# Attention layer over small graphs on eight cores: scores by pairs, work moved to GpSimd, last store in halves

**Trace summary.** One profiled execution on the slowest core, in us unless ns is written; L12 is line 12 of the kernel. 1 busy time (PEld: TensorE's weight loads), 2 busy tenths in 40 slices (PEclk: granted clock), 3 DMA queues, 4 the chain that ended last, 5 costly groups with the idle time before them and its releaser, 6 DMA issues.

```text
span 108.3 us, 2906 instructions; the slowest of 8 cores (105.5 to 108.3 us)
## 1 busy us (share of the span) xinstructions
PE 99.9 (92%) x938; PEld 92.1 (85%) x938; DVE 78.3 (72%) x307; ACT 75.4 (70%) x245; POOL 35.6 (33%) x41
## 2 busy tenths in 40 slices
PE   4997958969999999999999998999999999999990
PEld 4976847867978888989898986989999999999990
DVE  0489568399989999998999985698469883015711
ACT  3153739399989999999777159977497993069500
POOL 3017708005895574800263150002894000000000
PEclk9999999999999999999999999999999999999999
DMA  2998999921001010110020201000000202000032
GB/s 62 212 259 73 231 301 260 287 73 43 10 19 37 18 35 13 44 36 13 7 49 7 54 4 48 0 0 6 0 0 3 97 8 95 0 0 0 0 101 99
DMA packets 8559, 7.05 MB, mean 65 GB/s; under 512 B 1632, under 2 KB 8288, under 8 KB 8544
## 3 DMA queue, kind: packets, MB, share of 16 engines
q1 hardware_dynamic: 8128, 6.47, 22.8%
q10 hardware_dynamic: 416, 0.39, 1.7%
HBM read 5.78 MB, written 1.08 MB: 63 GB/s over the span
## 4 chain that ended last, share of the span: by engine, by line
PE 72%; DMA 14%; SPq 5%; ACT 2%; DVE 2%; issue 2%; DVEq 0%
PE bank L1075 21%; PE bank L1056 19%; DMA mlp_raw<-in_w 14%; PE bank L988 6%; PE bank L1015 6%; PE bank L1003 4%; PE bank L893 4%; PE bank L921 4%; PE bank L974 4%; PE bank L927 2%; PE bank L1028 2%; SPq L252 1%; ACT L536 1%; PE bank L911 1%; SPq L249 1%
## 5 line engine op out<-in xcount | busy, mean ns | idle before, releaser
L443 ACT ACTIVATE pw<-pw,min_z 128x128 f32<-128x128 f32 x64 | 25.0, 395 | 3.5 <-DVE min_z L640 3.5
L730 DVE TENSOR_TENSOR h_lo<-h_sb,h_hi 128x256 fp32r<-128x256 f32 x32 | 15.0, 482 | 13.4 <-ACT h_sb L482 13.4
L1056 PE MATMUL bank<-n_hi,mlp_hi 128*128 128x256 f32 x64 | 18.8, 294 | 0.0
L1075 PE MATMUL bank<-mlp_hi,h_hi 128*128 128x256 f32 x64 | 18.0, 281 | 0.1
L1056 PE MATMUL bank<-n_lo,mlp_hi 128*128 128x256 f32 x64 | 18.0, 282 | 0.0
L1056 PE MATMUL bank<-n_hi,mlp_lo 128*128 128x256 f32 x64 | 18.0, 282 | 0.0
L1075 PE MATMUL bank<-mlp_hi,h_lo 128*128 128x256 f32 x64 | 17.9, 280 | 0.0
L1075 PE MATMUL bank<-mlp_lo,h_hi 128*128 128x256 f32 x64 | 17.9, 280 | 0.0
L640 DVE CUSTOM_DVE_ANT_0 pw<-bank,mask_add 128x128 f32<-128x128 f32 x64 | 14.5, 286 | 1.0 <-PE bank L974 0.4
L342 POOL TENSOR_TENSOR mlp_lo<-mlp_raw,mlp_hi 128x512 fp32r<-128x512 f32 x8 | 11.0, 1384 | 5.2 <-DVE mlp_hi L685 5.2
L1056 PEld LDWEIGHTS bank<-n_hi,mlp_hi 128*128 128x128 f32 x64 | 12.1, 189 | 0.4 <-issue 0.2
(11 more groups left out here) (82 smaller groups left out, 234.9 us busy)
## 6 DMA issues: line engine op xcount, KB each, us to landing
mlp_raw<-in_w SPq DMA_DIRECT2D x2, 1024.0 KB, 14.1
r_cols<-r_dram SPq DMA_DIRECT2D x32, 32.0 KB, 1.8
xs<-in_x SPq DMA_DIRECT2D x3, 256.0 KB, 9.8
out<-xs SPq DMA_DIRECT2D x3, 256.0 KB, 2.2
r_dram<-r_blocks SPq DMA_DIRECT2D x32, 1.0 KB
qkv_raw<-in_wk ACTq DMA_DIRECT2D x1, 256.0 KB, 4.8
qkv_raw<-in_wq SPq DMA_DIRECT2D x1, 256.0 KB, 5.5
qkv_raw<-in_wv SPq DMA_DIRECT2D x1, 256.0 KB, 6.7
```

The costliest lines, as they stand in the source:

```text
L443: nc.scalar.activation(pw[:, u, h, :], pw[:, u, h, :], ACT.Exp, bias=min_z[:, u, h:h + 1], scale=-1.0, accum_out=sums[:, g, h:h + 1]).then ...
L730: nc.vector.tensor_tensor(h_lo[:, n % HB, :], h_sb[:, n % 2, :], h_hi[:, n % HB, :].bitcast(FP32), ALU.subtract).then_inc(h_lo_done, 1)
L1056: mm = nc.tensor.matmul(up_ps(i, f), a[:, k, outs], b[:, i % 2, k, :], start=(n == 0), stop=(n == len(terms) - 1))
L1075: mm = nc.tensor.matmul(y_ps(i, j), a[:, n % HB, toks], b[:, f, :], start=(f == 0 and u == 0), stop=(f == FT - 1 and u == 2))
```

**Timings so far.**

- Time, median of 3 runs: 109.75 us (109.55 to 110.79)
- The profiled execution's own time: 110.12 us
- Its span on the slowest core: 108.3 us
- Busy there: TensorE (PE): 99.9 us, 92%
- VectorE (DVE): 78.3 us, 72%
- ScalarE (ACT): 75.4 us, 70%
- GpSimd (POOL): 35.6 us, 33%
- Chain that ended last: PE / DMA / the sync engine's DMA queue: 72% / 14% / 5%

**Task.**

```python
nx = layernorm(x, ln1_g, ln1_b)
q, k, v = nx @ Wq + bq, nx @ Wk + bk, nx @ Wv + bv      # split into 8 heads
scores = einsum('bqhd,bkhd->bhqk', q, k) / sqrt(32)
scores = where(adj, scores, -1e9)
out = einsum('bhqk,bkhd->bqhd', softmax(scores), v)
x = x + out @ Wo + bo
nx = layernorm(x, ln2_g, ln2_b)
return x + gelu(nx @ W1 + b1) @ W2 + b2
```

**Modification.** Scores are computed for both graphs of a pair in one step, into whole banks 2 to 5. The rounding of the MLP weights, the second norm of all pairs, and the first norm of pairs 1 to 3 go from VectorE to GpSimd; the copies of queries (pairs 1 to 3) and of head sums go from ScalarE to VectorE. At the start, ScalarE writes three of the four tiles of the first transposed rows (before: two), VectorE rounds the query weights and makes both of their lower halves, and the first query product is put between the upper and lower key products. Four warm-up matmuls are added. The orders of all lists are set anew. For the last graph, the products of MLP column blocks 6 and 7 are made by halves of the output columns into two other banks; each half is added and stored by itself, the second through ScalarE's queue.

```diff
-        s_ps = [bank[2 + j][:, 0:KT * S].rearrange("p (k t) -> p k t", k=KT) for j in range(HPT)]
+        s_ps = [bank[2 + j][:, :].rearrange("p (u k t) -> p u k t", u=2, k=KT) for j in range(HPT)]
 # sync engine: stores
-            for g in (G - 2, G - 1):
-                sp.wait_ge(y_out, g + 1)
-                sp.dma_start(out_graphs[:, g:g + 1, :], xs[:, g:g + 1, :]).then_inc(out_done, 16)
+            sp.wait_ge(y_out, G - 1)
+            sp.dma_start(out_graphs[:, G - 2:G - 1, :], xs[:, G - 2:G - 1, :]).then_inc(out_done, 16)
+            sp.wait_ge(y_half_out[0], 1)
+            sp.dma_start(out[G - 1, :, 0:P], xs[:, G - 1, 0:P]).then_inc(out_done, 16)
 # GpSimd: new steps (mlp_upper, pair_norm and norm_2 as VectorE had them)
+                nc.gpsimd.tensor_copy(mlp_hi[:, n, part], mlp_raw[:, n, part]).then_inc(mlp_hi_done, 1)
+                    nc.gpsimd.tensor_scalar(nx[:, i % 2, j, :], xs[:, g, :], mv[:, g, 0:1],
+                                            rstd[:, g:g + 1], ALU.subtract, ALU.mult).then_inc(nx_done, 1)
+                    last = nc.gpsimd.tensor_scalar(nx2[:, i % 2, j, :], xs[:, g, :], mv2[:, g, 0:1],
+                                                   rstd2[:, g:g + 1], ALU.subtract, ALU.mult)
             inv_std(0)
-            weights_lo(Q, slice(1, 2))
             inv_std(1)
+            pair_norm(1)
             masks(0)
-            masks(1)
-            masks(2)
             weights_lo(V, slice(0, 2))
             lower_half(1)
+            add_out_bias(0)
+            inv_std(2)
+            pair_norm(2)
+            masks(1)
+            mlp_upper(0)
+            lower_half(2)
+            mlp_upper(1)
+            mlp_lower(0)
...
 # ScalarE
+            def first_transposed_out(k):
+                act.wait_ge(cols_in, 16)
+                act.wait_ge(t_mm, k + 1)
+                act.wait_ge(hi_done[k], 1)
+                nc.scalar.activation(nt_sb[:, k, :], t_ps(0, k), ACT.Identity,
+                                     scale=ln_cols[:, 0, k:k + 1], bias=ln_cols[:, 1, k:k + 1]).then_inc(nt_done[k], 1)
+            def last_store():
+                act.wait_ge(y_half_out[1], 1)
+                act.dma_start(out[G - 1, :, P:H], xs[:, G - 1, P:H]).then_inc(out_done, 16)
             weights_hi(K)
+            first_transposed_out(1)
             first_upper()
-            weights_hi(Q)
-            first_transposed_out()
+            first_transposed_out(0)
+            weights_hi(V)
             keys_out(0, [0])
             keys_out(0, [1])
-            weights_hi(V)
+            first_query_out()
             transposed_out(1)
 # VectorE
+            def query_weights_hi():
+                dve.wait_ge(qkv_in[Q], 16)
+                nc.vector.tensor_copy(wqkv_hi[:, Q, :, :], qkv_raw[:, Q, :, :]).then_inc(w_hi[Q], 1)
+            def heads_out(g):
+                dve.wait_ge(pv_mm, g + 1)
+                if g > 1:
+                    dve.wait_ge(o_scaled, g - 1)
+                nc.vector.tensor_copy(o_sb[:, g % 2, :, :], o_ps).then_inc(o_out, 1)
+            def part_out():
+                dve.wait_ge(xb2_done, PAIRS)
+                dve.wait_ge(y_part, 1)
+                nc.vector.tensor_tensor(xs[:, G - 1, :], y_ps(PAIRS - 1, 1), xs[:, G - 1, :], ALU.add).then_inc(y_part_out, 1)
+            def last_outputs(c):
+                part = slice(c * P, (c + 1) * P)
+                dve.wait_ge(y_part_out, 1)
+                dve.wait_ge(y_last, c + 1)
+                nc.vector.tensor_tensor(xs[:, G - 1, part], bank[UP_BANKS[PAIRS - 1][c]][:, 0:P], xs[:, G - 1, part],
+                                        ALU.add).then_inc(y_half_out[c], 1)
             weights_lo(K, 0)
             weights_lo(K, 1)
-            first_halves()
+            query_weights_hi()
+            first_upper()
+            weights_lo(Q, 0)
+            weights_lo(Q, 1)
             pair_stats(1)
             variances(1)
             first_lower(0)
             first_lower(1)
-            weights_lo(Q, 0)
-            pair_norm(1)
-            first_query_out(0)
-            first_query_out(1)
+            second_query_out()
             pair_stats(2)
+            upper_half(1)
             scores_out(0, 0)
-            upper_half(1)
             scores_out(0, 1)
             values_out(0)
             variances(2)
...
 # TensorE
-            def scores(g, ks=range(KT)):
-                i, toks = g // 2, slice(g % 2 * S, g % 2 * S + S)
-                if g > 0:
-                    pe.wait_ge(z_done, HEADS * g)
+            def scores(i, ks=range(KT)):
+                if i > 0:
+                    pe.wait_ge(z_done, 2 * HEADS * i)
                 for k in ks:
                     pe.wait_ge(k_out, KT * i + k + 1)
-                    pe.wait_ge(q_out, KT * i + k + 1)
-                    for j in range(HPT):
+                    pe.wait_ge(q_out, KT * i + (k + 1 if i > 0 else KT))
+                    for u in range(2):
+                        toks = slice(u * S, u * S + S)
+                        for j in range(HPT):
...
+            def last_down(c):
+                part = slice(c * P, (c + 1) * P)
+                for f in (FT - 2, FT - 1):
+                    n = FT * (PAIRS - 1) + f
+                    pe.wait_ge(h_lo_done, n + 1)
+                    pe.wait_ge(mlp_lo_done, CHUNKS + f * CHUNKS // FT + 1)
+                    for u, (a, b) in enumerate(((h_hi, w2_hi), (h_hi, w2_lo), (h_lo, w2_hi))):
+                        mm = nc.tensor.matmul(bank[UP_BANKS[PAIRS - 1][c]][:, 0:P], a[:, n % HB, S:T2], b[:, f, part],
+                                              start=(f == FT - 2 and u == 0), stop=(f == FT - 1 and u == 2))
+                mm.then_inc(y_last, 1)
             project_upper(K, k_ps(0, 1), 0, 1)
+            project_upper(Q, q_ps(0, 0), 0, 0)
+            warm_up(3)
             project_lower(K, k_ps(0, 0), 0, 0)
             project_lower(K, k_ps(0, 1), 0, 1)
-            project_upper(Q, q_ps(0, 0), 0, 0)
             project_lower(Q, q_ps(0, 0), 0, 0)
             project_upper(Q, q_ps(0, 1), 0, 1)
             project_lower(Q, q_ps(0, 1), 0, 1)
             transposed(1)
+            warm_up(1)
             scores(0, [0])
             scores(0, [1])
             values(0)
             second_keys()
             weights_transposed(0, 0)
-            scores(1)
             queries(1)
+            transposed(2)
             weights_transposed(0, 1)
-            transposed(2)
             values(1)
-            scores(2)
+            scores(1)
             weighted_values(0)
...
             down(3, 6, [0])
             down(3, 7, [0])
-            down(3, 6, [1])
-            down(3, 7, [1])
+            last_down(0)
+            last_down(1)
```

More of the change, by code:

```diff
@@ L238, in build_gnn_layer @@
         y_out = sem("y_out")
+        y_part = sem("y_part")
+        y_part_out = sem("y_part_out")
+        y_last = sem("y_last")
+        y_half_out = [sem("y_half0_out"), sem("y_half1_out")]
         block = ctx.enter_context(nc.Block())
@@ L324, in weights_lo @@
                                         wqkv_hi[:, n, ks, :].bitcast(FP32), ALU.subtract)\
-                    .then_inc(w_lo[n], 1 if n == Q else KT)
+                    .then_inc(w_lo[n], KT)
             def masks(i):
@@ L344, in mlp_lower, with mlp_upper, pair_norm, norm_2 @@
                     .then_inc(mlp_lo_done, 1)
+            def mlp_upper(c):
+                n, part = c // CHUNKS, bass.ts(c % CHUNKS, KT * FF // CHUNKS)
+                pool.wait_ge(mlp_in[n], 16)
+                nc.gpsimd.tensor_copy(mlp_hi[:, n, part], mlp_raw[:, n, part]).then_inc(mlp_hi_done, 1)
+            def pair_norm(i):
+                pool.wait_ge(rstd_done, i + 1)
+                if i > 1:
+                    pool.wait_ge(t_mm, KT * (i - 1))
+                for j in range(2):
+                    g = 2 * i + j
+                    nc.gpsimd.tensor_scalar(nx[:, i % 2, j, :], xs[:, g, :], mv[:, g, 0:1],
+                                            rstd[:, g:g + 1], ALU.subtract, ALU.mult).then_inc(nx_done, 1)
+            def norm_2(i):
+                pool.wait_ge(rstd2_done, i + 1)
+                if i > 1:
+                    pool.wait_ge(t2_mm, i - 1)
+                for j in range(2):
+                    g = 2 * i + j
+                    last = nc.gpsimd.tensor_scalar(nx2[:, i % 2, j, :], xs[:, g, :], mv2[:, g, 0:1],
+                                                   rstd2[:, g:g + 1], ALU.subtract, ALU.mult)
+                last.then_inc(nx2_done, 1)
             def inv_std2(i):
@@ L361, in _ @@
             inv_std(0)
-            weights_lo(Q, slice(1, 2))
             inv_std(1)
+            pair_norm(1)
             masks(0)
-            masks(1)
-            masks(2)
             weights_lo(V, slice(0, 2))
             lower_half(1)
-            masks(3)
[L370 to L375, removed]
+            add_out_bias(0)
[6 more added lines that the diff above has]
+            mlp_lower(0)
```

(286 more changed lines are left out.)

14 lines of the change are left out of this document (1 added, 13 removed).

**Forecast.** TensorE was taken to bound the kernel, its chain hardly breaking from 23 to 106 us. Sum: 109.75 - 1.9 + 0.5 + 0.8 - 0.3 - 0.5 = 108.35 us; predicted 108.3 us, range 106.5 to 110.2.

**Outcome.** New time over old: 1.033, so slower.

The changed kernel took 112.97 us (median; 112.89 to 113.99) beside 109.78 us for the kernel before: a ratio of 1.033 (95% interval 1.030 to 1.037). The change made the kernel slower by 3.3%; the forecast was 108.3 us.

What follows compares the result with a forecast made beforehand.

Steps and rivals of the forecast that it cites:

- Work moved to other engines is worth little in the saturated middle: From 23 to 106 us TensorE's chain hardly breaks; moving work off ScalarE and VectorE was held worth little there.
- way to a slower kernel: 128-column product at 0.215 us together with new waits for GpSimd's norms: 111.0 us; slower by over 1% given 0.19.
- 1.5 to 2 us off the slowest core, as VectorE no longer stands at the rounding of W1: Slowest core: VectorE's 1.87 us wait for W1's load moves to GpSimd, shortening TensorE's gaps; 1.9 us in the sum.
- the gap of 1.26 us before the upper half of pair 1: TensorE's gap for pair 1's upper half, claimed to shorten because the rounding moves ahead of score work.
- 0.5 us lost in the first rows: Start: ScalarE writes block 0's upper half later, VectorE rounds query weights first; 0.5 us lost, warm-ups included.
- 0.8 us more at the end, 0.3 back: End: twelve 128-column products for six of 256 cost 0.8 us more; shorter add and smaller store return 0.3 us.
- 0.5 us from small later gaps: Small later gaps: 0.5 us taken off in the sum.

**Why the prediction was wrong.**

The forecast was 108.3 us (106.5 to 110.2), and 112.97 us was measured. The main cause is the length of GpSimd's norm. The change moved fourteen norm instructions of 128x256 from VectorE, where one took 0.41 us, to GpSimd, where it took 1.22 to 1.26 us, and GpSimd's queue in front of and behind them became full (busy for 34.0 of the 40 us from 10 to 50 us, 21.0 before). TensorE then waited 3.2 us for these norms. This was shown both ways. Moved alone into the kernel before, the norms cost 4.6%, partly by themselves and partly by the GpSimd work that stood behind them. Cut to a quarter of their columns in the changed kernel (0.59 to 0.61 us), they left TensorE no wait for a norm, the time came to 110.55 us, and the ratio to the kernel before went from 1.033 to 0.990 (0.974 to 1.005). The new orders, the pairwise scores and the halved last graph, all still in that kernel, can therefore cost little in sum. None of them was tried alone, nor was the rounding of the MLP weights (eight instructions of 0.61 us), which also fills GpSimd's queue.

**"Work moved to other engines is worth little in the saturated middle": the step that failed.** It asked what the engines that gave up work would gain, and gave no term to what the receiving engine would take: the sum put the longer norms at nothing, and they made TensorE wait 3.2 us. The norm is a link of TensorE's chain: statistics, reciprocal root, norm, transposes. The trace of the kernel before priced it within bounds: GpSimd took 1.28 us for a two-input instruction of 128x512 and 0.41 us for a mask of 128x256. Seven pairs of norms, each norm up to 0.9 us longer than VectorE's 0.41, are up to 12 us of new latency, of which TensorE feels what nothing else covers. The prediction named waits for these norms only in its way to a slower kernel (111.0 us), together with a product of 128 columns at the price of a single-precision pass. That product turned out cheap, so the norms and the first rows alone went beyond this case.

The Trainium skill, GPSIMD Engine Reference, section 4.1 (Engine selection), gives elementwise work to VectorE and holds GpSimd to be about 2 times slower for two inputs and roughly at line rate for one. Read for the norm, which has one tensor input, that last clause would make GpSimd little slower than VectorE; here it took three times as long, and the measurement decides.

**"1.5 to 2 us off the slowest core, as VectorE no longer stands at the rounding of W1": right as a mechanism, given back.** In the kernel before, VectorE stood there for a late load on the slowest core, and the norm of pair 2 stood behind it. VectorE no longer waits there, and the gap of 1.26 us before the upper half of pair 1 is gone as well. On core 3, which had this delay, the transposes of pair 2 ended at about 22.3 us in place of 23.4. But on core 0, which had no such delay, they ended at 21.8 in place of about 20.5. In the changed kernel TensorE waited 1.0 to 1.5 us for GpSimd's first norms on every core.

**"0.5 us lost in the first rows": mis-sized, and a second cause.** ScalarE now makes one more copy ahead of the upper half of column block 0, which TensorE needs first. That half came 1.5 us later (TensorE's wait went from 0.3 to 1.8 us); on core 2 TensorE waited 3.8 us for it. The prediction saw this order and priced it too low. It left out what follows on the clock: after such a wait core 2 had a granted clock of 0.70 between 10 and 15 us (part of it at 1.2 GHz, the lower of the two levels, instead of 2.4), and 256-column products went there from 0.12 to 0.2 us apart. After a wait of 1.8 us some cores kept the full clock and others did not. In the profiled execution the cores at a mean clock of 0.980 to 0.985 spanned 110.7 to 112.1 us, those at 0.996 or more 109.3 to 109.8. Writing the upper half first gave all cores at least 0.996 and brought the ratio from 1.033 to 1.020. A core that had kept its clock gained nothing by it: it waited longer at the first GpSimd norms instead. Where those norms were cut to a quarter, the same exchange took the time from 110.55 to 109.03 us.

**"0.8 us more at the end, 0.3 back": right within 0.2 us.** The last graph's products were made by halves of the columns, and 0.8 us was a guess between nothing and 1.87. The twelve products of 128 columns took 1.30 us (0.108 us each) in place of 0.71 for six of 256, so 0.6 us more. The last add took 0.29 us in place of 0.42 and the store 1.6 in place of 1.7, so about 0.2 us came back.

**"0.5 us from small later gaps": wrong way.** The later gaps were to shrink. The 0.64 us for which TensorE had waited before the second transposes of pair 2 is gone, but its second transposes of three pairs now wait 2.1 us for GpSimd's norms.

**What to carry to other kernels.**

Before work is moved to an idle engine, price the instruction on the engine that receives it, and add that latency wherever it is a link of the bottleneck's chain; a busy share of 33% says nothing of it. Then see what stands behind it in the receiver's queue, which comes later too. And moving a step back is no undoing once other work has filled the time beside it: here the norms, put back on VectorE beside GpSimd's own instructions, made the kernel slower still.

**What the runs showed of the hardware.**

- GpSimd's norm (one tensor, two values by row, single precision) took 1.23 us for 256 columns and 0.59 for 64: by these two about 0.38 us fixed and 3.3 ns a column, an estimate. With two constants it took 1.07 to 1.09 us. Its rounding copy of 512 columns took only 0.61 us, so a price for "one-input work on GpSimd" can't be carried from one instruction to another.
- With the norms put back on VectorE in the changed order, a norm took from 0.40 us up to 1.45 us; two took 2.13 us while GpSimd ran two two-input instructions. The Trainium skill, GPSIMD Engine Reference, section 1 (Specifications), says that GpSimd shares its SBUF interfaces with VectorE, with contention where a VectorE instruction runs in a two-port mode or has two SBUF inputs. These 2.13 us would fit that; whether the norm runs in such a mode, and whether this contention is what holds it, no run shows.
- An fp32r product of 128 columns took 0.108 us beside 0.118 for 256, so halving the columns saved next to nothing.
